# Product order, last-group homes and inverse-sum layout in an attention and ternary-FFN kernel on eight cores

**Profiler page.** The page is one execution under the profiler, slowest core; times in us unless marked ns, Lnnn a source line. Parts: engine busy times, 40 slices in busy tenths (PEclk is TensorE's granted clock), DMA queues, the critical chain, the costliest instruction groups (busy, mean ns, idle before and its releaser), DMA issues.

```text
span 188.2 us, 3129 instructions; the slowest of 8 cores (184.4 to 188.2 us)
## 1 busy us (share of the span) xinstructions
PE 173.5 (92%) x1150; PEld 158.4 (84%) x1150; DVE 110.0 (58%) x220; ACT 105.2 (56%) x191; POOL 103.8 (55%) x72
## 2 busy tenths in 40 slices
PE   6988899999994999999999999999999999999643
PEld 6987689999883888998898899978889998899622
DVE  0399937997545065865794454753216397323773
ACT  3677882788448132799651457793814664232540
POOL 5379999975919500299799356999300245002230
PEclk9999999999997999999999999999999999999996
DMA  4895231877863314588303538980300033000001
GB/s 91 278 303 190 104 54 53 309 179 173 196 135 111 111 38 105 125 200 206 109 9 115 129 93 196 212 239 31 111 0 0 3 112 111 0 3 0 0 0 56
DMA packets 9679, 21.13 MB, mean 112 GB/s; under 512 B 2624, under 2 KB 4416, under 8 KB 9664
## 3 DMA queue, kind: packets, MB, share of 16 engines
q1 hardware_dynamic: 9664, 20.93, 41.4%
HBM read 12.26 MB, written 0.28 MB: 67 GB/s over the span
## 4 chain that ended last, share of the span: by engine, by line
PE 45%; DVE 17%; SPq 16%; DMA 9%; ACT 5%; issue 4%; POOL 3%; ACTq 0%
PE ring L588 28%; PE scores L588 14%; SPq L425 14%; DMA pT<-turn 5%; DMA keys_raw<-in_keys 4%; DVE turn L874 3%; DVE scores L863 2%; DVE stats L890 2%; ACT pT L786 2%; PE ring L635 2%; DVE qk L920 1%; POOL wo_s L489 1%; POOL pT L482 1%; ACT turn L778 1%; DVE shift L904 1%
## 5 line engine op out<-in xcount | busy, mean ns | idle before, releaser
L588 PE MATMUL ring<-pT,xn 128*128 128x512 f32 (+3 forms) x288 | 55.7, 349 | 2.7 <-POOL pT L482 2.7
L588 PEld LDWEIGHTS ring<-pT,xn 128*128 128x128 f32 x288 | 49.0, 192 | 9.4 <-issue 2.8
L588 PE MATMUL scores<-xT,qk 128*128 128x512 f32 (+3 forms) x288 | 55.8, 345 | 0.6 <-ACT turn L778 0.5
L482 POOL TENSOR_TENSOR pT<-pT 128x1024 fp32r<-128x1024 f32 x16 | 38.2, 2399 | 29.7 <-ACT pT L786 29.7
L588 PEld LDWEIGHTS scores<-xT,qk 128*128 128x128 f32 x288 | 46.2, 189 | 6.1 <-ACT turn L778 1.0
L778 ACT ACTIVATE turn<-scores,negmax 128x128 f32<-128x128 f32 (+7 forms) x32 | 23.7, 740 | 21.4 <-DVE negmax L863 21.2
L863 DVE CUSTOM_DVE_ANT_0 scores<-scores,mask 128x128 f32<-128x128 f32 (+7 forms) x32 | 24.3, 761 | 18.1 <-PE scores L588 18.0
L920 DVE TENSOR_TENSOR uT<-ring,uT 128x512 fp32r<-128x512 f32 x16 | 10.9, 684 | 24.5 <-ACT uT L841 24.5
L489 POOL TENSOR_TENSOR wo_s<-wo_raw,wo_s 128x1024 fp32r<-128x1024 f32 x3 | 7.2, 2407 | 30.7 <-ACT wo_s L792 30.7
L841 ACT ACTIVATE uT<-ring 128x512 fp32r<-128x512 f32 x16 | 9.5, 595 | 25.3 <-PE ring L588 25.3
L874 DVE STREAM_TRANSPOSE turn<-turn 128x768 f32<-128x768 f32 (+7 forms) x20 | 16.6, 829 | 10.3 <-ACT turn L778 10.2
(11 more groups left out here) (93 smaller groups left out, 211.9 us busy)
## 6 DMA issues: line engine op xcount, KB each, us to landing
pT<-turn SPq DMA_DIRECT2D x48, 128.0 KB, 2.3
wq_raw<-in_wq SPq DMA_DIRECT2D x4, 512.0 KB, 7.8
wk_raw<-in_wk SPq DMA_DIRECT2D x4, 512.0 KB, 6.0
wv_raw<-in_wv SPq DMA_DIRECT2D x4, 512.0 KB, 4.2
wo_raw<-in_wo SPq DMA_DIRECT2D x4, 512.0 KB, 5.5
keys_raw<-inv_rows SPq DMA_DIRECT2D x4, 512.0 KB, 3.8
pT<-turn SPq DMA_DIRECT2D x32, 64.0 KB, 2.0
keys_raw<-in_keys SPq DMA_DIRECT2D x4, 256.0 KB, 7.9
```

The lines of the kernel that those rows point to most:

```text
L482: pool.tensor_tensor(chunk(half, LO, c), f32(chunk(half, LO, c)), f32(chunk(half, HI, c)), ALU.subtract).then_inc(plo_ready, 1)
L588: mm = pe.matmul(dst, stationary(a), moving(m), start=(first and i == 0), stop=(last and i == len(PASSES) - 1), skip_group_check=True)
```

**Old kernel.**

| what | before |
|---|---|
| timed runs, us | 202.53 (median), 203.27, 188.13 |
| profiled execution, us | 189.94 |
| span of its slowest core, us | 188.2 (cores 184.4 to 188.2) |
| TensorE matmul busy (PE) | 173.5 us, 92% |
| TensorE weight load busy (PEld) | 158.4 us, 84% |
| VectorE, ScalarE, GpSimd busy | 110.0, 105.2, 103.8 us |
| chain that ended last | PE 45%, DVE 17%, SP queue 16%, DMA 9% |

**Computes.**

```python
# x: (2, 1024, 256); 16 heads of 128; W_Q, W_K, W_V: (16, 128, 256); W_O: (16, 256, 128)
n = (x - mean) / sqrt(var + 1e-5)
q, k, v = n @ W_Q.T, n @ W_K.T, n @ W_V.T             # per head
p = softmax(where(causal, -1e9, q @ k.T / sqrt(128)))
x = x + sum_over_heads((p @ v) @ W_O.T)
n = layernorm(x) * gamma + beta
w = clip(round(weight / (mean(abs(weight)) + 1e-5)), -1, 1)
out = x + layernorm2(n, gamma, beta) @ w.T + bias     # second normalisation inside, 256 -> 256
```

**Change tried.**

- A product begins with the high parts and waits for the low parts later (`split_product` with its three passes becomes `products` with a list of passes; each caller places its waits between the passes). This holds for q, qk, s, u, z, o and ff. The rows' split `xn` becomes two items, high (`xnh`) and low (`xn`).
- In the last group, the parts of z go into the tile of q, and those of the output weights into the tile of the key weights. `za` and `oa` go; the `o` items of groups 2 and 3 are one per row tile.
- The inverted sums are turned 32 by 32 on VectorE before they are stored, in four stores per group in place of one, so that z reads them contiguously.
- Bias, gamma and beta come as one array of 128 rows, in one load in place of three.
- All five lists have new orders; there are 86 warm-up matmuls in place of 106.

```diff
-PASSES = ((HI, LO), (HI, HI), (LO, HI))
+HIGH, LOW_WEIGHT, LOW_DATA = ((HI, HI),), ((LO, HI),), ((HI, LO),)
 # TENSOR, start
-    ("warm", 54), ("x", 4), ("warm", 28, 1), ("q", 0, 0), ("q", 1, 0), ("x", 2), ("warm", 8, 2), ("qk", 0, 0),
-    ("warm", 8, 3), ("qk", 1, 0), ("x", 0), ("qk", 3, 0), ("qk", 2, 0), ("x", 1), ("x", 3), ("warm", 8, 4), ("s", 0, 0), ...
+    ("warm", 57), ("x", 4), ("warm", 23, 1), ("x", 1), ("q", 0, 0), ("q", 1, 0), ("warm", 6, 2), ("qk", 0, 0),
+    ("x", 0), ("qk", 1, 0), ("qk", 3, 0), ("qk", 2, 0), ("x", 2), ("x", 3), ("s", 2, 0), ("s", 5, 0), ...
 # TENSOR, end
-    ("u", 0, 1, 3), ("u", 0, 0, 3), ("o", 2), ("za",), ("z", 0, 3), ("z", 1, 3), ("bw",), ("oa",), ("o", 0, 3),
-    ("o", 1, 3), ("xf", 0), ("xf", 1), ("ff", 0), ("ff", 1),
+    ... ("u", 0, 0, 3), ("u", 0, 1, 3), ("u", 1, 0, 3), ("u", 1, 1, 3), ("o", 1, 2), ("z", 0, 3),
+    ("z", 1, 3), ("o", 0, 2), ("o", 1, 3), ("o", 0, 3), ("bw",), ("xf", 1), ("xf", 0), ("ff", 1), ("ff", 0),
...
         def wait_weights(engine, which, G):
             engine.wait_ge(w_in[which], 16 * (G + 1))
-            if G > 0:
+            if (which, G) == ("o", LAST):
+                engine.wait_ge(job_done, max(job["qk", k, LAST] for k in range(4)) + 1)
+            elif G > 0:
                 engine.wait_ge(job_done, 1 + max(n for i, n in job.items() if i[0] == READER[which] and i[-1] == G - 1))
+        def parts_of(which, G):
+            return wk_s if (which, G) == ("o", LAST) else PARTS[which]
+        def z_home(G):
+            return qT if G == LAST else zT
...
-                    sp.dma_start(inv_rows[G].rearrange("(p g) -> p g", p=P), inv[:, G, :]).then_inc(inv_out, 16)
+                    for h in range(HEADS):
+                        sp.dma_start(inv_rows[G, h * TOK:(h + 1) * TOK].rearrange("(g i) -> g i", g=GRAN),
+                                     inv_T[h * Q:h * Q + GRAN, G, :]).then_inc(inv_out, 16)
...
-            def split_product(dst, stationary, moving, first, last):
-                for i, (a, m) in enumerate(PASSES):
+            def products(kinds, dst, stationary, moving, first=False, last=False):
+                for i, (a, m) in enumerate(kinds):
                     mm = pe.matmul(dst, stationary(a), moving(m), start=(first and i == 0),
...
             def weighted_rows(half, kd, G, dst):
+                if not turned:
+                    pe.wait_ge(phi_ready, max(hip_no[half, c, G] for c in range(CHUNKS[half])))
                 for j in range(n_keys):
+                    part(HIGH, j, first=j == 0)
+                for j in range(n_keys):
+                    part(LOW_WEIGHT, j)
+                if not turned:
+                    pe.wait_ge(plo_ready, max(chunk_no[half, c, G] for c in range(CHUNKS[half])))
+                for j in range(n_keys):
+                    mm = part(LOW_DATA, j, last=j == n_keys - 1)
-                    if (half, G) not in by_tensor and j == 0:
-                        pe.wait_ge(plo_ready, max(chunk_no[half, c, G] for c in range(CHUNKS[half])))
-                    mm = split_product(blocks[:, :, lo * Q:], lambda a: xn[:, a, j, kd * P:(kd + 1) * P], ...)
...
+            def project_o(tiles, G, dst):
+                wait_split(pe, "o", G)
+                order = sorted(range(2), key=lambda pair: zhi_no[pair, G])
+                for n, pair in enumerate(order):
+                    pe.wait_ge(z_hi, zhi_no[pair, G])
+                    part(HIGH + LOW_DATA, pair, first=n == 0)
+                for n, pair in enumerate(order):
+                    wait_z(pe, pair, G)
+                    mm = part(LOW_WEIGHT, pair, last=n == 1)
...
-                dve.reciprocal(inv[:, G, :], rowsum[:, G, :]).then_inc(inv_ready, 1)
+                dve.reciprocal(inv[:, G, 0:GRAN], rowsum[:, G, :]).then_inc(inv_step, 1)
+                dve.wait_ge(inv_step, G + 1)
+                dve.transpose(inv_T[:, G, :], inv[:, G, :]).then_inc(inv_ready, 1)
```

More of the change, by code:

```diff
@@ L69 @@
-    ("high", "v", 2), ("exp", 5, 3), ("exp", 0, 3), ("u", 0, 1, 2), ("exp", 6, 3), ("table", "sqrt"), ("exp", 7, 3),
[3 rows of a table removed]
-    ("u", 0, 0, 3), ("high", "o", 3), ("zhi", 0, 3), ("zhi", 1, 3), ("std", 5), ("rows", 5), ("std", 6), ("xf", 0),
-    ("xf", 1),
+    ("std", 4), ("rows", 4), ("std", 1), ("x", 4), ("high", "q", 0, 0), ("high", "q", 0, 1), ("x", 1), ("std", 0),
+    ("std", 2), ("q", 0, 0), ("high", "k", 0, 0), ("high", "k", 0, 1), ("q", 1, 0), ("rows", 2), ("std", 3),
+    ("qk", 0, 0), ("x", 0), ("qk", 1, 0), ("qk", 3, 0), ("qk", 2, 0), ("x", 2), ("table", "exp"), ("x", 3),
@@ new lines @@
+    ("qk", 1, 3), ("hip", 0, 0, 2), ("high", "o", 1), ("qk", 0, 3), ("hip", 0, 1, 2), ("zhi", 0, 1),
+    ("high", "v", 2), ("exp", 1, 3), ("zhi", 1, 1), ("hip", 1, 0, 2), ("hip", 1, 2, 2), ("u", 0, 1, 2),
+    ("hip", 1, 3, 2), ("u", 0, 0, 2), ("exp", 7, 3), ("exp", 2, 3), ("hip", 1, 1, 2), ("high", "o", 2),
+    ("exp", 0, 3), ("exp", 4, 3), ("t", 1, 3), ("exp", 5, 3), ("exp", 3, 3), ("u", 1, 1, 2), ("high", "o", 3),
+    ("u", 1, 0, 2), ("t", 4, 3), ("t", 0, 3), ("t", 5, 3), ("exp", 6, 3), ("t", 9, 3), ("t", 3, 3), ("t", 2, 3),
@@ L75 @@
+    ("table", "sqrt"), ("t", 8, 3), ("t", 7, 3), ("t", 6, 3), ("high", "v", 3), ("zhi", 0, 2), ("zhi", 1, 2),
+    ("u", 0, 0, 3), ("u", 0, 1, 3), ("u", 1, 0, 3), ("u", 1, 1, 3), ("zhi", 0, 3), ("zhi", 1, 3), ("std", 6),
+    ("std", 5), ("xf", 1), ("xf", 0),
 )
 VECTOR = (
-    ("stat", 4), ("rstd", 4), ("stat", 2), ("x", 4), ("rstd", 2), ("stat", 0), ("stat", 3), ("rstd", 0), ("q", 0, 0),
-    ("rstd", 3), ("low", "k", 0, 0), ("stat", 1), ("q", 1, 0), ("rstd", 1), ("x", 2), ("qk", 0, 0), ("mask",),
@@ L89 @@
[L89 to L91 removed]
[4 rows of a table removed]
[L96 to L97 removed]
+    ("stat", 4), ("rstd", 4), ("stat", 1), ("rstd", 1), ("x", 4), ("stat", 0), ("stat", 2), ("rstd", 0), ("x", 1),
@@ new lines @@
+    ("flip", 4, 2), ("flip", 7, 2), ("max", 5, 2), ("u", 0, 1, 1), ("wsum",), ("max", 6, 2), ("flip", 5, 2),
+    ("flip", 6, 2), ("u", 0, 0, 1), ("max", 2, 2), ("flip", 2, 2), ("inv", 2), ("u", 1, 0, 1), ("qk", 2, 3),
+    ("qk", 3, 3), ("u", 1, 1, 1), ("qk", 1, 3), ("o", 0), ("qk", 0, 3), ("z", 0, 1), ("z", 1, 1), ("max", 1, 3),
+    ("zlo", 0, 1), ("max", 7, 3), ("max", 2, 3), ("u", 0, 1, 2), ("u", 0, 0, 2), ("o", 1), ("max", 0, 3),
[4 rows of a table added]
+    ("stat", 6), ("o", 0, 3), ("rstd", 6), ("stat", 5), ("rows", 6), ("rstd", 5), ("rows", 5), ("bw",), ("xf", 1),
@@ L98 @@
+    ("xf", 0), ("ff", 1), ("ff", 0),
 )
 GPSIMD = (
[L100 to L103, removed]
@@ L104 @@
-    ("lop", 1, 3, 1), ("lop", 1, 0, 1), ("lop", 1, 2, 1), ("zlo", 0, 0), ("low", "v", 1), ("tern",),
-    ("lop", 0, 0, 2), ("lop", 0, 1, 2), ("low", "o", 1), ("lop", 1, 0, 2), ("lop", 1, 3, 2), ("lop", 1, 2, 2),
-    ("lop", 1, 1, 2), ("zlo", 0, 1), ("low", "v", 2), ("low", "o", 2), ("zlo", 1, 2), ("low", "v", 3),
-    ("low", "o", 3), ("bias", 0), ("bias", 1),
+    ("clear", 1), ("rows", 1), ("low", "q", 0, 0), ("low", "q", 0, 1), ("rows", 0), ("low", "k", 0, 0),
+    ("low", "k", 0, 1), ("xnh", 1), ("rows", 3), ("xnh", 0), ("xn", 0), ("xnh", 2), ("xn", 1), ("low", "q", 1),
@@ new lines @@
+    ("low", "k", 1), ("xnh", 3), ("xn", 3), ("xn", 2), ("split", "v", 0), ("low", "q", 2), ("split", "o", 0),
+    ("low", "k", 2), ("lop", 1, 3, 0), ("lop", 1, 1, 0), ("lop", 1, 2, 0), ("clear", 0), ("lop", 1, 0, 0),
+    ("low", "q", 3), ("beta",), ("lop", 0, 1, 1), ("lop", 0, 0, 1), ("low", "k", 3), ("lop", 1, 0, 1),
+    ("lop", 1, 1, 1), ("lop", 1, 3, 1), ("low", "v", 1), ("lop", 1, 2, 1), ("zlo", 0, 0), ("tern",),
+    ("lop", 0, 0, 2), ("low", "o", 1), ("lop", 0, 1, 2), ("lop", 1, 0, 2), ("zlo", 1, 1), ("lop", 1, 3, 2),
@@ L108 @@
+    ("lop", 1, 2, 2), ("lop", 1, 1, 2), ("low", "v", 2), ("low", "o", 2), ("low", "o", 3), ("low", "v", 3),
+    ("zlo", 1, 2), ("zlo", 0, 3), ("bias", 1), ("bias", 0),
 )
 SYNC = (
-    ("x", 4), ("load", "q", 0), ("x", 2), ("x", 0), ("x", 3), ("load", "k", 0), ("x", 1), ("load", "v", 0), ("pos",),
-    ("load", "o", 0), ("load", "q", 1), ("load", "k", 1), ("small",), ("load", "q", 2), ("load", "k", 2),
-    ("load", "v", 1), ("wave", 1, 0, 0), ("wave", 1, 2, 0), ("wave", 1, 1, 0), ("load", "q", 3), ("wave", 1, 3, 0),
@@ L142, in attention_ffn @@
     SECOND = KT + OT
-    JOBS = [i for i in TENSOR if i[0] not in ("s", "warm", "za", "oa")]
+    JOBS = [i for i in TENSOR if i[0] not in ("s", "warm")]
     job = {item: n for n, item in enumerate(JOBS)}
@@ L301, in wait_split, with load_weights, wait_high @@
                 engine.wait_ge(w_ready[which], whole_no[which, G] + 1)
+        def load_weights(engine, which, G):
+            if G > 0:
+                wait_split(engine, which, G - 1)
+            engine.dma_start(RAW[which][:, :, :], SRC[which][G]).then_inc(w_in[which], 16)
+        def parts_of(which, G):
+            return wk_s if (which, G) == ("o", LAST) else PARTS[which]
+        def wait_high(engine, which, G, pair=None):
+            if G == 0 and which in HALVED:
```

(220 more changed lines are left out.)

149 lines of the change are left out of this document (70 added, 79 removed), and 34 rows, old and new, of tables (SCALAR, TENSOR, VECTOR).

**Estimate beforehand.** TensorE, its matmuls busy 92% of the span, was taken to bound the kernel. Gains of 4.4 (middle), 2.4 (end) and 0.6 us (start), 7.4 off 188.13, with about 0.8 lost, gave 181.5 us; 178 to 187 in 8 of 10.

**Outcome.** Run time went down by 4.4%.

The changed kernel takes 180.84 us (median; 180.55 to 180.89). Its ratio to the kernel before is 0.956, 95% interval 0.947 to 0.965: 4.4% faster. 180.84 / 0.956 gives 189.2 us for it here, so the change brought about 8.3 us.

What follows compares the result with a forecast made beforehand.

Steps and rivals of the forecast that it cites:

- the start: First 20 us: q no longer needs to wait 0.57 us for the low rows; counted as 0.6 us.
- the middle: Hole near 57 us, first long u: 2.67 us wait vanishes, full clock returns 0.7 and 1.0; about 4.4 us.
- the end: Last 17 us: output weights ready early, half an o fills the wait for z; 2.4 us after low z waits.
- The wait did not vanish: First u of the long half: about 4 us of high products run first, so the 2.67 us wait should vanish.
- The 0.8 us kept for new waits: Whole kernel, no place named: about 0.8 us of the summed gain lost to new waits.
- The way to a slower kernel: SP queue: nine more stores at 0.58 us delay three groups' waves 1.7 us each; 192 us; slower: chance 0.08.

**Why the prediction was right on the time and wrong on where the gain comes from.**

The kernel went to 180.84 us, a ratio of 0.956 (0.947 to 0.965); 181.5 us with a range of 178 to 187 had been forecast, by a sum of 7.4 us less 0.8, taken off 188.13 us; about 8.3 us came, off 189.2. The main cause: high products run first while the low parts are still being made, in item lists that count on it. Putting only the waits for low parts back in front took the kernel to 188.7 us, ratio 0.998 (0.994 to 1.002), so the new lists and tiles alone gain nothing. The late waits alone (in all products but z and o), in the old lists and tiles, gave 187.2 us, 0.990 (0.986 to 0.994). Together they give 4.4%.

That the sum came so near is in part luck. By the medians of the eight cores the start gave 1.5 us where 0.6 had been forecast, the middle 2.4 where 4.4 had, and the end 3.9 where 2.4 had: too much in one term made up for too little in the other two.

- **The hole in the middle: the step that failed.** The forecast gave the late waits the 2.67 us that TensorE stood idle for low probabilities before the first u (probabilities by normalised rows) of the long half, and 1.7 us of lowered clock, "together about 4.4 us". The mechanism was right: 16 of the 24 products of that u do not need the low data, and with the waits in front again in u alone all cores waited 3.6 us there and the kernel took 187.98 us, 0.985 (0.975 to 0.995). What failed is counting one core's hole as time of the whole kernel. It stood on the slowest core only, and the next core's span was 1.3 us shorter (186.9 against 188.2 us). The other seven had 0 to 1.4 us there at full clock, and four of them lost 1.5 to 2.2 us at score tiles waiting for ScalarE.

  With late waits alone no core waited over 0.44 us at that u, yet the gain was 1.0%, about 1.9 us. In its profiled execution another core had a score wait of 2.60 us with half clock behind it, and a span of 187.4 us; in eight of its ten executions the slowest core's span was 184.9 to 185.7 us, against 178.7 us in the profile of the changed kernel. A hole that one of eight cores has alone is worth at most the distance to the next core; the 1.9 us, from other executions, lie near those 1.3 us and far from 4.4. The new lists took the score waits away: with them none over 0.1 us was left, even with all waits in front, and with both changes the stretch from the first score to the last u fell from between 143.3 and 147.2 us to 142.5 us on all cores.
- **The wait did not vanish.** 0.56 us is left on each core, the only wait of TensorE over 0.1 us between the first score and the last output product. The new lists bring TensorE to that u at 52.6 us in place of 56.4, ahead of its low data; this is also a reason why the waits matter more in the new lists than in the old. And the work that can run first was counted too long, as "about 4 us", two thirds of the 6.21 us that the 24 products took; part of those ran at half clock, as the windows of the kernel before show (columns: stretch, length, busy time of PE, PEld, DVE, ACT and POOL, granted clock, DMA share, GB/s). At full clock, in the changed kernel, the 16 take 3.24 us.

```profile
58.00:60.00 2.00, 0.95 (x2) 0.83 (x3) 1.67 (x3) 2.00 (x6) 2.00 (x2) 0.64 0.14 51
60.00:62.00 2.00, 2.00 (x6) 1.57 (x5) 1.49 (x2) 0.26 (x1) 2.00 (x2) 0.51 0.00 0
```

- **The end: 2.4 us forecast, 3.0 us measured** on the profiled cores (19.3 to 16.3 us from the last u to the end). The forecast blamed the 1.70 us idle time before the last output products on the low weights, ready at 175.39. The last to come was the low part of z (u through the value weights), on VectorE, at 175.99 + 0.69 = 176.68 against a start at 176.78. Timeline of the kernel before:

```profile
173.95 1.15 DVE L931 TENSOR_TENSOR own_norm<-ring,keys_raw 128x512 f32<-128x512 f32 x1 [1.47 <-PE ring L588]
175.01 1.06 DVE L931 TENSOR_TENSOR keys_raw<-ring,keys_raw 128x512 f32<-128x512 f32 x1
175.99 0.69 DVE L954 TENSOR_TENSOR zT<-own_norm,zT 128x512 fp32r<-128x512 f32 x1
```

  In the changed kernel three things work together: an output product of group 2 fills the wait for z (with it ahead of z again, the last output product ended 1.2 us later on every core), the last products wait for low z only behind their high part (all waits in front made the end 1.6 us longer), and the weights are ready early. With the weights alone back in their own tile, and their split where the new lists then allow it, the kernel took 186.68 us, 0.988 (0.981 to 0.995): the tile is a condition of the new end. The turned sums add 0.25 us by the trace; the time does not show it.
- **The start: 0.6 us forecast, 1.8 us measured** (first score at 21.7 before, 19.9 after, on the profiled cores). The forecast's reason, that q no longer waits 0.57 us for the low rows, is not what gave it: q starts 0.25 us sooner but then waits 0.47 us for its low weights, and ends at 13.83 us in place of 13.36. The gain lies behind q. Putting all waits in front takes back about 0.5 us; the rest goes with the new loads and lists: in the trace, statistics on the first key rows begin at 5.64 us in place of 8.57. That share was not tried alone and is not shown.
- **The 0.8 us kept for new waits** was about what came: 0.56 us at that u, while the 0.47 us at q stand in place of 0.57.
- **The way to a slower kernel** (the added stores of the inverted sums hold up the transfers of the probabilities, TensorE waits at each u and the clock falls, 192 us) did not come about. The four stores of the sums take 1.36 us of the queue for one group, more than one store's 0.58 us, but no u of groups 1 and 2 waited for its data.

**What to carry to other kernels.**

Moving a wait behind the work that does not need it pays only where the order puts that work there, and an order that brings work forward pays only once the wait has moved: judge the two together, and undo each alone. On several cores read the waits of every core before pricing a hole, since taking away the slowest core's worst wait gains at most the distance to the next core. For an idle time before an item, look up when each of its operands was ready; the last one is the cause, not the one that the change happens to move.

**What the runs showed of the hardware.**

The same wait cost different cores different clocks. With the changed kernel's waits for low parts all put back in front, each core stood idle 3.3 to 3.4 us before the same product. Two cores kept the full 2.4 GHz, and took 146.0 us from the first score product to the last u; two ran at the 1.2 GHz level for a while from about the end of that wait on and took 147.5 and 147.6 us; four stayed there longer and took about 148.5 us. So beside its own length the same hole cost 0, 1.6 or 2.5 us. Shorter holes were followed by the lower level too: one of 2.67 us in the kernel before, and one of 2.60 us in it with late waits alone. The whole price of a hole is read from the granted clock behind it. The Trainium skill (TensorE: Matmul & The Clock Gate, "What's actually happening") describes a gate with two levels, half and full. This case agrees: in the four windows of 2 us behind the 3.38 us wait the slowest core's granted clock was 0.50 three times, and then 0.90, where it changed within the window.
